# Order of the state additions and the residual on VectorE in a chunked delta-rule attention

### Which function is being tuned?

```python
def step(S, inp):
    qt, kt, vt, at, gkt = inp
    Sp = S * jnp.exp(gkt)[..., None]
    u = jnp.einsum('bhk,bhkv->bhv', at, Sp) + vt
    S = Sp + jnp.einsum('bhk,bhv->bhkv', kt, u)
    o = jnp.einsum('bhk,bhkv->bhv', qt, S)
    return (S, o)
...
gate = jax.nn.sigmoid(x @ Wg1 @ Wg2)
out = out * gate
...
out = (out - mu) * jax.lax.rsqrt(var + 1e-05) * norm_w
return out @ Wo
...
x = _layernorm(x + _L0_attn_ref(x, ...), axis=-1)
x = _layernorm(x + _L0_ffn_ref(x, ...), axis=-1)
```

### What does the change do?

In an odd gap VectorE ran: addition 0, the gating, addition 1, the residual, additions 2 and 3. Now it runs: addition 0, the gating, additions 1, 2 and 3, the residual. Nothing else differs. The last addition signals the state as ready (`s_add`), the residual signals its bank as read (`s_y`).

```diff
                 i = tile(gap, 3)
                 if i is not None:
                     gated(i)
                 if M is not None and j % 2:
-                    add_gains(M, j // 2, (1,))
+                    add_gains(M, j // 2, (1, 2, 3))
                 i = tile(gap, 7)
                 if i is not None:
                     residual(i)
-                if M is not None and j % 2:
-                    add_gains(M, j // 2, (2, 3))
                 m = on(gap, 9)
                 if m is not None:
                     copy_coefficients(m)
```

### What did one profiled run look like?

How to read it: one execution, slowest core, us unless ns; L and a number is a source line. 1 busy time by engine, 2 the same in 40 slices (tenths; PEclk the granted TensorE clock), 3 DMA queues, 4 the chain that set the end, 5 groups by cost and what they waited for, 6 DMA issues and landing times. The chain is left out here.

```text
span 1901.1 us, 58602 instructions
## 1 busy us (share of the span) xinstructions
PE 1552.0 (82%) x22400; PEld 1149.7 (60%) x22400; DVE 1267.1 (67%) x3941; ACT 800.1 (42%) x1727; POOL 1024.4 (54%) x1401
## 2 busy tenths in 40 slices
PE   3677888888978888888888888871399999999997
PEld 2466666666766666666666667661264665566465
DVE  3465866857768668577586686665676777677641
ACT  1444545545555455455554554441123322322331
POOL 8345746648467475575574755452214633643564
PEclk9788988889989889898888898785599999999999
DMA  1223223333333333333323333223103312311320
GB/s 39 79 80 83 84 78 105 101 84 86 100 94 86 83 96 105 80 89 95 105 85 86 97 106 81 87 83 131 45 11 102 98 39 86 111 53 65 104 67 22
DMA packets 124490, 157.39 MB, mean 83 GB/s; under 512 B 32816, under 2 KB 99392, under 8 KB 122048
## 3 DMA queue, kind: packets, MB, share of 16 engines
q1 hardware_dynamic: 116032, 128.65, 23.6%
q0 software_dynamic: 8192, 25.17, 4.4%
HBM read 86.36 MB, written 50.59 MB: 72 GB/s over the span
## 5 line engine op out<-in xcount | busy, mean ns | idle before, releaser
L1104 POOL TENSOR_TENSOR FS<-S,frow 32x512 f32<-32x512 f32 x256 | 301.5, 1178 | 208.4 <-DVE S L1299 171.1
L1763 PE MATMUL e_hp<-e_ht,e_w_sb 128*128 128x512 f32 x512 | 245.8, 623 | 14.5 <-ACT e_ht L1806 10.1
L1299 DVE TENSOR_TENSOR S<-s,FS 32x512 f32<-32x512 f32 x256 | 175.7, 686 | 117.3 <-PE s L630 112.5
L1111 POOL TENSOR_TENSOR rs<-ve,mhalf 128x1 f32<-128x1 f32 x192 | 104.9, 547 | 238.3 <-DVE ve L1319 227.1
L1776 PE MATMUL e_op<-e_w_sb,e_h 128*128 128x256 f32 x1024 | 232.7, 384 | 0.0
L1776 PEld LDWEIGHTS e_op<-e_w_sb,e_h 128*128 128x128 f32 x1024 | 189.8, 190 | 26.7 <-issue 0.5
L1075 POOL TENSOR_TENSOR rn<-ssq,mhalf 128x32 f32<-128x32 f32 x32 | 180.5, 5640 | 23.2 <-DVE ssq L1175 23.1
L1763 PEld LDWEIGHTS e_hp<-e_ht,e_w_sb 128*128 128x128 f32 x512 | 90.9, 194 | 101.4 <-issue 98.9
L1815 ACT ACTIVATE e_h<-e_hp,e_b_sb 128x512 f32<-128x512 f32 x128 | 87.8, 687 | 144.5 <-PE e_hp L1763 144.2
L1828 ACT ACTIVATE e_fin<-e_yb,e_shift,e_rs 128x256 f32<-128x256 f32 x64 | 38.3, 599 | 230.1 <-POOL e_shift L1667 230.1
L491 PE MATMUL ring<-w_kv,xr 128*128 128x512 f32 x256 | 119.2, 610 | 19.2 <-DVE w_o L1164 18.3
(11 more groups left out here) (212 smaller groups left out, 3425.7 us busy)
## 6 DMA issues: line engine op xcount, KB each, us to landing
p_d<-stage SPq DMA_DIRECT2D x16, 1024.0 KB, 5.2
PB<-p_d SPq DMA_DIRECT2D x256, 64.0 KB
e_w_sb<-in_L_ffn_w SPq DMA_DIRECT2D x16, 1024.0 KB, 7.4
xr<-in_xt SPq DMA_DIRECT2D x32, 256.0 KB, 3.4
bd<-kc SPq DMA_DIRECT2D x256, 32.0 KB, 2.0
LL<-kq SPq DMA_DIRECT2D x256, 32.0 KB, 2.0
xg<-in_xt SPq DMA_DIRECT2D x32, 256.0 KB, 4.0
inverse_d<-stage SPq DMA_DIRECT2D x32, 256.0 KB, 3.2
```

What stands on the lines that cost most here:

```text
L1104: g_.tensor_tensor(FS[own, :, :], st, frow[own, m % 2, :, c].unsqueeze(2).to_broadcast([32, 32, 16]), ALU.mult).then_inc(s_fs, 1)
L1111: g_.tensor_tensor(rs[:, i:i + 1], ve[:, i:i + 1], mhalf[:, 0:1], ALU.pow).then_inc(s_rs[i], 1)
L1299: last = TT_(st, gn, fs, ALU.add)
L1763: last = nc.tensor.matmul(hp[n % 2][:, :], w1_sb[:, par, k, f * P:(f + 1) * P], ht[:, k, th * 512:(th + 1) * 512], start=(k == 0), stop=(k ...
```

### How fast was the old version?

| | |
|---|---|
| median of 3 runs | 1910.15 us (1903.79 to 1921.28) |
| the profiled execution | 1902.87 us, span 1901.1 us |
| mean granted TensorE clock | 0.887 |
| PE busy | 1552.0 us (82%) |
| DVE busy | 1267.1 us (67%) |
| POOL busy | 1024.4 us (54%) |
| ACT busy | 800.1 us (42%) |

### Faster or slower?

The kernel now needs 1.4% more time.

| | before | after |
|---|---|---|
| median | 1908.05 us (4 runs, 1903.79 to 1921.28) | 1931.62 us (4 runs, 1926.07 to 1937.45) |
| the profiled execution | 1902.87 us, span 1901.1 us | 1932.24 us, span 1930.5 us |
| mean granted TensorE clock | 0.887 | 0.879 |
| DVE busy | 1267.1 us | 1263.2 us |

Ratio after to before 1.0137, 95% interval 1.0099 to 1.0175: the kernel became slower by 23.6 us. VectorE's work is the same. Nearly all of the loss lies in the attention phase: the last residual began at 1281.93 us before and at 1309.50 us after, 27.6 us later in the two profiled executions, whose spans differ by 29.4 us.

A forecast was written before the change was run, and what follows sets the result against it. It took a cycle of PE, DVE, ACT and SyncE's queue, returning 16 times, to bound the attention phase: 16 x 1.40 = 22 us, less a few periods, about 18 us slower, so 1928 us, between 1908 and 1942.

The forecast's parts named there:

- The q projection has no slack and starts 1.40 us later: In one odd gap of eight, PE already idles until the residual frees its PSUM bank, so q starts 1.40 us later.
- The delay runs over ACT, the store of P, the copy of the inverse and SyncE's loads to the grams: After the q projection each step waits for the one before, so nearly all of the 1.40 us reaches the gram.
- The earlier state gains next to nothing, as TensorE then meets the wait for k's blocks: State's 17 PE waits, 30.1 us, are where gain lies; PE then meets k's blocks' wait, which the state does not shorten.
- Some periods escape, so 18 us and not 22: Attention phase: 16 x 1.40 = 22 us lost, less a few periods where something else is last, about 18 us.
- The way named for the other side: State bounds the period: 0.42 and 2.57 us kept, 16 x 3 = 48, less 22: 1884 us; faster by over 1%: 0.12.

### Why was the prediction right, and what it mis-sized?

Main cause of the outcome: with the additions in a row ahead of the residual, the residual comes 1.40 us later, and in one of the four odd gaps of a block TensorE's first q projection (the first of two q projections in a block) needs the PSUM bank that the residual frees. TensorE's wait there grew from 0.43 us to 1.86 us in 11 blocks of 13 and to 1.61 and 1.69 us in the other two, and that projection stands at the head of the chain that paces the block. With the old order put back in that gap alone the kernel took 1904.95 us, ratio 0.9989 to before; with the new order in that gap alone it took 1939.26 us, ratio 1.0168; with it everywhere 1931.62 us, ratio 1.0137.

- **The q projection has no slack and starts 1.40 us later: right.** Its wait for the residual rose from 5.6 to 23.8 us in 13 waits, 1.40 us each. The prediction counted 16; the first three q projections run ahead of the first residual and wait for none.
- **The delay runs over ACT, the store of P, the copy of the inverse and SyncE's loads to the grams: right.** In a block where the clock was full in both, the distances along the chain up to the loads were the same before and after, to 0.1 us: 7.36 and 7.37 us from the q projection to the store, 5.32 and 5.28 us from the store to the copy of the inverse. Issuing the store of P ahead of the load of the x rows, and nothing else, made the kernel before 19.2 us faster (ratio 0.9922) and took the kernel after back to 1904.73 us (0.9976). The store had stood in the queue behind a load of x rows that waits for ACT's normalisation, 194.1 us in 22 waits in the kernel before; with the store first that load's waits are 39.7 us, and the store waits only for ACT's copies of P. The store's own row is 0.45 us long while ACT was released 5.3 us after its start. The Trainium skill ("Perfetto Trace Analysis", section "Per-instruction lifecycle: what the profiler-reported window actually captures") says that with DMAs the whole data movement lies outside the reported window; this trace agrees, and the step has to be sized by who waits for it.
- **The earlier state gains next to nothing, as TensorE then meets the wait for k's blocks: right in the gain, not in the wait.** TensorE's waits for the state fell from 30.1 to 3.1 us, yet with the new order in the three gaps without that q projection the ratio was 0.9989 (0.9968 to 1.0009). In the profiled executions a block was 0.55 us shorter there; 16 x 0.55 = 8.8 us would be a ratio of 0.9954, outside the interval of the timed runs. The wait for k's blocks did not grow, it fell from 55.4 to 46.9 us. The wait of SyncE's loads that grew was the one for the inverse's blocks, from 8.5 to 30.2 us.
- **Some periods escape, so 18 us and not 22: right for the wait, too small for the loss.** Three of 16 periods escaped and none of the other 13: 13 x 1.40 = 18.2 us, the growth of the wait. The measured loss is 23.6 us. There was a further cost that the prediction did not have: behind the longer idle time the q projection itself ran slower in 8 of 13 blocks.

This further cost, by windows of the kernel after (length, busy time and count of each engine, granted clock, DMA share, GB/s), from the gating to the q projection and over its matmuls:

```profile
1062.90:1065.90 3.00, 0.79 (x6) 0.42 (x4) 2.91 (x7) 2.07 (x4) 3.00 (x1) 0.95 0.01 3
1065.90:1068.90 3.00, 2.94 (x7) 2.40 (x8) 2.79 (x8) 0.00 (x0) 2.86 (x2) 0.50 0.00 0
```

and of the kernel before:

```profile
1043.85:1045.40 1.55, 0.77 (x6) 0.42 (x4) 1.51 (x4) 1.38 (x3) 1.55 (x1) 1.00 0.00 0
1045.40:1047.50 2.10, 2.04 (x10) 1.78 (x11) 1.99 (x5) 0.72 (x3) 2.10 (x1) 1.00 0.00 0
```

The granted clock was 0.50 over the q matmuls of the kernel after, the lower level of 1.2 GHz, and 1.00 over those of the kernel before, 2.4 GHz. The same eight matmuls took 3.49 us instead of 1.99, so the store of P came 8.85 us after the start of the projection instead of 7.36. The Trainium skill ("TensorE: Matmul & The Clock Gate", section "HAM oscillation — how this bites in real kernels") describes waits between bursts of matmuls behind which each burst starts at the lower clock; the trace agrees for 8 of the 13 blocks, while in three of the other five the projection ran at full clock behind the same 1.86 us. From the gating to the store of the inverse the chain took 16.32 us before; after, it took 17.74 us in the five blocks with the fast projection and 19.76 us in the eight with the slow one, 18.98 us in the mean. So it grew by 2.66 us a block, 1.43 us by the order itself and the rest in the blocks with the slow clock. A block grew by 1.49 us only, as its part outside the chain became 1.17 us shorter. That part became shorter both with the new order in the other three gaps alone (0.68 us) and with it in that gap alone (0.52 us), each read from one profiled execution; which wait gave it back is open. So a term that the prediction lacked (the slow clock) and one that it put at nothing (what comes back outside the chain) offset each other in large part. That a loss put at 18 us was measured at 23.6 us, and not further off, is in part luck.

The way named for the other side, that the state bounds the period and 1884 us result, did not come about. The wait for the state was real, but what it would have saved was short of the loads of SyncE.

### What carries over to other kernels?

Where engines share a small ring of banks, an instruction that frees a bank is as much on the path as one that makes a result: before moving it back, find the round that takes the bank next and read what its wait is now. A recorded wait, even one of 0.43 us, meant no slack here, and the later start reached the loads at the far end of an in-order queue undiminished (7.37 against 7.36 us and 5.28 against 5.32 us between the steps). Look at the order in such a queue too: moving one store ahead of one load gained 19.2 us, where the order on VectorE had cost 23.6 us. A shorter wait for the moved result (here 30.1 to 3.1 us) is no gain until the next wait in line is shown to be shorter too.

### What did the runs show of the hardware that was not expected?

An idle time of TensorE of 1.86 us instead of 0.43 us, after two short groups of transposes, went with a fall of the granted clock from 1.00 to 0.50 just when the next matmuls began, in 8 of 13 blocks; before, with 0.43 us, it happened in none of 13. In the two other kernels with the long wait it was 9 and 10 of 13, in the two others with the short wait 1 and 0. So the long wait goes with the slow clock in all six kernels, but it does not decide alone: blocks with a wait of 1.86 us ran fast, and one with 0.43 us ran slow. What tells them apart is open.
